# Epsilon as a third triple in the aggregation of layer-norm statistics

**Profiler page.** The page is one execution under the profiler, slowest core; times in us unless marked ns, Lnnn a source line. Parts: engine busy times, 40 slices in busy tenths (PEclk is TensorE's granted clock), DMA queues, the critical chain, the costliest instruction groups (busy, mean ns, idle before and its releaser), DMA issues.

```text
span 2172.4 us, 44933 instructions
## 1 busy us (share of the span) xinstructions
PE 1959.6 (90%) x14885; PEld 1792.2 (82%) x14885; DVE 1643.6 (76%) x5344; ACT 1543.3 (71%) x4018; POOL 1056.8 (49%) x1229
## 2 busy tenths in 40 slices
PE   4999899988999899998999889998999989999756
PEld 3899888978898888988889788988889888898533
DVE  7765878777787877778787777778777787877674
ACT  3776696866879577885868668695777868686363
POOL 2546644455445654456444654446544564455200
PEclk8999999999999999999999999999999999999766
DMA  3201010110001101010101100011110111001011
GB/s 113 93 21 30 6 45 21 58 35 24 26 21 64 30 32 35 26 59 13 45 21 53 40 25 26 21 61 33 32 35 26 40 30 45 21 37 34 21 40 39
DMA packets 69437, 79.98 MB, mean 37 GB/s; under 512 B 4348, under 2 KB 59716, under 8 KB 69188
## 3 DMA queue, kind: packets, MB, share of 16 engines
q1 hardware_dynamic: 68800, 76.58, 11.1%
q10 hardware_dynamic: 388, 0.29, 0.1%
HBM read 68.21 MB, written 8.65 MB: 35 GB/s over the span
## 4 chain that ended last, share of the span: by engine, by line
PE 42%; ACT 26%; DVE 17%; issue 7%; POOL 4%; DMA 1%; ACTq 0%; POOLq 0%; DVEq 0%
PE ps L1435 13%; ACT u L899 7%; PE ps L1454 7%; PE ps L1288 5%; PE ps L1416 3%; PE ps L1469 3%; ACT gf L929 3%; DVE u L1064 3%; ACT L929 3%; ACT z L905 3%; PE ps L1303 2%; PE ps L1375 2%; PE ps L1417 2%; POOL gl L774 2%; ACT gh L941 2%
## 5 line engine op out<-in xcount | busy, mean ns | idle before, releaser
L774 POOL TENSOR_TENSOR gl<-gf,gh 128x512 fp32r<-128x512 f32 x384 | 521.3, 1360 | 536.8 <-ACT gh L941 533.9
L929 ACT ACTIVATE gf<-ps,cols 128x256 f32<-128x256 f32 x768 | 311.8, 482 | 80.0 <-PE ps L1435 78.7
L1435 PE MATMUL ps<-hTh,W1h 128*128 128x256 f32 x1536 | 337.2, 302 | 16.8 <-issue 12.7
L1435 PE MATMUL ps<-hTh,W1l 128*128 128x256 f32 x1536 | 317.6, 289 | 0.0
L1435 PE MATMUL ps<-hTl,W1h 128*128 128x256 f32 x1536 | 317.3, 289 | 0.0
L1454 PE MATMUL ps<-W2h,gh 128*128 128x258 f32 x1536 | 271.8, 300 | 3.3 <-ACT gh L941 1.8
L1435 PEld LDWEIGHTS ps<-hTh,W1h 128*128 128x128 f32 x1536 | 245.2, 197 | 22.9 <-issue 17.3
L1469 PE MATMUL ps<-W2h,gl 128*128 128x258 f32 x1536 | 253.5, 296 | 4.6 <-POOL gl L774 4.6
L1454 PE MATMUL ps<-W2l,gh 128*128 128x258 f32 x1536 | 248.0, 284 | 0.0
L1435 PEld LDWEIGHTS ps<-hTh,W1l 128*128 128x128 f32 x1536 | 245.9, 196 | 0.0
L1435 PEld LDWEIGHTS ps<-hTl,W1h 128*128 128x128 f32 x1536 | 245.5, 196 | 0.2 <-POOL hTl L751 0.2
(11 more groups left out here) (225 smaller groups left out, 4309.9 us busy)
## 6 DMA issues: line engine op xcount, KB each, us to landing
u<-target_rows SPq DMA_DIRECT2D x60, 512.0 KB, 4.1
xc<-in_x_dram SPq DMA_DIRECT2D x64, 128.0 KB, 3.7
xt<-in_x_dram SPq DMA_DIRECT2D x16, 512.0 KB, 4.5
out_dram<-V SPq DMA_DIRECT2D x15, 512.0 KB, 3.2
u<-in_L_gnn_W_dram SPq DMA_DIRECT2D x12, 512.0 KB, 3.8
adjM<-in_adj_dram SPq DMA_DIRECT2D x32, 128.0 KB, 2.2
adjT<-in_adj_dram SPq DMA_DIRECT2D x15, 256.0 KB, 4.0
xc<-target_rows SPq DMA_DIRECT2D x4, 512.0 KB, 4.3
```

The lines of the kernel that those rows point to most:

```text
L774: pool.tensor_tensor(gl[:, (FP * o + p) % NS, :], gf[:, (FP * o + p) % NG, :], gh[:, (FP * o + p) % NS, :].bitcast(F32), ALU.subtract).the ...
L929: i = act.activation(gf[:, (FP * o + p) % NG, c * CM:(c + 1) * CM], ps[:, FF1 + p % 2, c * CM:(c + 1) * CM], ACT.Gelu, bias=b1T[:, l, 2 * ...
L1435: ins = pe.matmul(ps[:, FF1 + p % 2, c % 2 * CM:(c % 2 + 1) * CM], w[:, l, k, c * P:(c + 1) * P], v[s % 2][:, k, :], start=(i == 0 and k = ...
```

**Starting point.**

| what | value |
|---|---|
| median time | 2177.06 us |
| the profiled execution | 2174.12 us, span 2172.4 us |
| busy share PE / DVE / ACT / POOL | 90% / 76% / 71% / 49% |
| chain that ended last: PE / ACT / DVE / issue / POOL | 42% / 26% / 17% / 7% / 4% |
| DVE's waits for `rstd`, by line | 44.4 (z), 23.9 (xc), 5.3 (wh), 4.2 (hT), 2.3 (xc), 0.2 (wx) us |
| granted clock of TensorE, mean | 0.954 |

**Reference program.**

```python
def _layernorm(x, axis=-1, eps=1e-05):
    m = jnp.mean(x, axis=axis, keepdims=True)
    v = jnp.var(x, axis=axis, keepdims=True)
    return (x - m) / jnp.sqrt(v + eps)
...
    h = jnp.maximum(_layernorm(x, axis=-1), 0.0)
    x = x + _L0_gnn_ref(h, adj, ...)      # 3 layers: attention, layer norm, feed-forward, layer norm
    h = jnp.maximum(_layernorm(x, axis=-1), 0.0)
    x = x + _L1_gnn_ref(h, adj, L1_gnn_W, L1_gnn_a)
    h = jnp.maximum(_layernorm(x, axis=-1), 0.0)
    x = x + _L2_gnn_ref(h, adj, L2_gnn_W_proj, L2_gnn_W_att, L2_gnn_b_att)
    h = jnp.maximum(_layernorm(x, axis=-1), 0.0)
    x = x + _L3_gnn_ref(h, adj, L3_gnn_weights, L3_gnn_bias)
```

**Patch.**

`bn_aggr` reads nine numbers in place of six: behind the two triples of a row stands a third, constant one with 0, 0 and 256 times epsilon, written once by VectorE ahead of everything (and for the last group of the tail, whose statistics lie in a reused tile, ahead of its first layer norm). The variance that it gives out holds epsilon. GpSimd's addition, its tile and its semaphores are gone, and the power reads the variance itself. The filler `idleP` now writes two numbers instead of four, in two places. All slots are as they were.

```diff
-        st6 = [sb(f"st6{i}", [P, ng[i], 6])[:, :, :] for i in range(4)]
+        st6 = [sb(f"st6{i}", [P, ng[i], 9])[:, :, :] for i in range(4)]
...
-        for t, w in ((st6, 6), (mv, 2)):
+        for t, w in ((st6, 9), (mv, 2)):
...
-            pool.memset(epsG[:, :], EPS).then_inc(i_pool.sem, 1)
...
-                pool.tensor_tensor(idleP[:, :], mhalf[:, :], mhalf[:, :], ALU.mult)
+                pool.tensor_tensor(idleP[:, 2 * k:2 * k + 2], mhalf[:, 0:2], mhalf[:, 0:2], ALU.mult)
...
-            def rsqrt(i, mv_ready, ve_ready, out_ready, seg, k=1):
+            def rsqrt(i, mv_ready, out_ready, seg, k=1):
 
                 pool.wait_ge(*mv_ready(seg, k))
-                pool.tensor_tensor(ve[i][:, :], mv[i][:, :, 1], epsG[:, 0:ng[i]], ALU.add).then_inc(ve_ready.sem, 1)
-                pool.wait_ge(*ve_ready(seg, k))
-                pool.tensor_tensor(rstd[i][:, :], ve[i][:, :], mhalf[:, 0:ng[i]], ALU.pow).then_inc(out_ready.sem, 1)
+                pool.tensor_tensor(rstd[i][:, :], mv[i][:, :, 1], mhalf[:, 0:ng[i]], ALU.pow).then_inc(out_ready.sem, 1)
...
         def _(dve):
+            def eps_triple(i):
+                dve.memset(st6[i][:, :, 6:8], 0.0)
+                dve.memset(st6[i][:, :, 8:9], D * EPS)
+
+            for i in (N1, N2, N0, work[0].stat):
+                eps_triple(i)
...
-                    ins = dve.bn_stats(st6[i][:, g, :], src(g))
+                    ins = dve.bn_stats(st6[i][:, g, 0:6], src(g))
...
                     if h == N_AT[stage_no - 1]:
+                        if stage_no == 1 and w is work[1]:
+                            eps_triple(w.stat)
```

More of the change, by code:

```diff
@@ L169, in build @@
         mhalf = sb("mhalf", [P, G])
-        epsG = sb("epsG", [P, G])
         idleP = sb("idleP", [P, G])
@@ L207, in build @@
         ng = (GM, G, GM, GM, G)
-        st6 = [sb(f"st6{i}", [P, ng[i], 6])[:, :, :] for i in range(4)]
+        st6 = [sb(f"st6{i}", [P, ng[i], 9])[:, :, :] for i in range(4)]
         mv = [sb(f"mv{i}", [P, ng[i], 2])[:, :, :] for i in range(4)]
-        ve = [sb(f"ve{i}", [P, ng[i]])[:, :] for i in range(4)]
         rstd = [sb(f"rstd{i}", [P, ng[i]])[:, :] for i in range(4)]
@@ L256, in in_main @@
             return a if len(shape) == 2 else a.rearrange("p (a b) -> p a b", a=shape[1])
-        for t, w in ((st6, 6), (mv, 2)):
+        for t, w in ((st6, 9), (mv, 2)):
             t.append(in_main("", [P, G, w]))
-        for t in (ve, rstd):
-            t.append(in_main("", [P, G]))
+        rstd.append(in_main("", [P, G]))
         work = [
@@ L314, in build @@
         ln0_mv = signal("ln0_mv")
-        ln0_ve = signal("ln0_ve")
         ln0_rstd = signal("ln0_rstd")
@@ L331, in build @@
         n1_mv = signal("n1_mv")
-        n1_ve = signal("n1_ve")
         n1_rstd = signal("n1_rstd")
@@ L346, in build @@
         n2_mv = signal("n2_mv")
-        n2_ve = signal("n2_ve")
         n2_rstd = signal("n2_rstd")
@@ L357, in build @@
         for name, earlier in (
-                ("q_bn", n1_bn), ("q_mv", n1_mv), ("q_ve", n1_ve), ("q_rstd", n1_rstd), ("q_z", hn_ready),
+                ("q_bn", n1_bn), ("q_mv", n1_mv), ("q_rstd", n1_rstd), ("q_z", hn_ready),
                 ("q_zT", hnT_filled), ("q_T", hT_ready),
@@ L387, in build @@
             w.q_mv = tail_signal(w, "q_mv", 3)
-            w.q_ve = tail_signal(w, "q_ve", 3)
             w.q_rstd = tail_signal(w, "q_rstd", 3)
@@ L697, in _ @@
             pool.memset(mhalf[:, :], -0.5).then_inc(i_pool.sem, 1)
-            pool.memset(epsG[:, :], EPS).then_inc(i_pool.sem, 1)
-            pool.wait_ge(*i_pool(0, 5))
+            pool.wait_ge(*i_pool(0, 4))
             eyes = [resI[:, k, 2:P + 2] for k in range(LX)]
@@ L704, in _, with carry_waits @@
             pool.wait_ge(*i_ident(0, 2 + LX))
-            def carry_waits():
-                pool.tensor_tensor(idleP[:, :], mhalf[:, :], mhalf[:, :], ALU.mult)
+            def carry_waits(k):
+                pool.tensor_tensor(idleP[:, 2 * k:2 * k + 2], mhalf[:, 0:2], mhalf[:, 0:2], ALU.mult)
             def mask0(c):
@@ L713, in mask0 @@
                     pool.wait_ge(*s_filled(c.before, 1))
-                carry_waits()
+                carry_waits(0)
                 pool.tensor_scalar(neg0[c.s][:, :, :], adjM[:, :, :], 0, MASKED, ALU.is_le,
@@ L720, in mask0 @@
                                    ALU.mult).then_inc(neg0_ready.sem, 1)
-            def rsqrt(i, mv_ready, ve_ready, out_ready, seg, k=1):
+            def rsqrt(i, mv_ready, out_ready, seg, k=1):
                 pool.wait_ge(*mv_ready(seg, k))
-                pool.tensor_tensor(ve[i][:, :], mv[i][:, :, 1], epsG[:, 0:ng[i]], ALU.add).then_inc(ve_ready.sem, 1)
-                pool.wait_ge(*ve_ready(seg, k))
-                pool.tensor_tensor(rstd[i][:, :], ve[i][:, :], mhalf[:, 0:ng[i]], ALU.pow).then_inc(out_ready.sem, 1)
+                pool.tensor_tensor(rstd[i][:, :], mv[i][:, :, 1], mhalf[:, 0:ng[i]], ALU.pow).then_inc(out_ready.sem, 1)
             def main(h, c):
                 if h == M_N2_RS and c.post:
-                    rsqrt(N2, n2_mv, n2_ve, n2_rstd, c.before)
+                    rsqrt(N2, n2_mv, n2_rstd, c.before)
                 if h == M_X1 and c.post and c.new:
@@ L742, in main @@
                 if h == M_LN0_RS and c.new:
-                    rsqrt(N0, ln0_mv, ln0_ve, ln0_rstd, c.n0)
+                    rsqrt(N0, ln0_mv, ln0_rstd, c.n0)
                 if h == M_MASK and c.new:
@@ L746, in main @@
                 if h == M_N1_RS:
-                    rsqrt(N1, n1_mv, n1_ve, n1_rstd, c.n)
+                    rsqrt(N1, n1_mv, n1_rstd, c.n)
                 if h == M_HTL:
@@ L760, in tail @@
                         pool.wait_ge(*w.o_filled(Seg(it, 2, r - 1), 2))
-                    carry_waits()
+                    carry_waits(1)
                     pool.tensor_scalar(w.neg1[:, :, :], w.adjT[:, :, :], 0, MASKED, ALU.is_le,
@@ L765, in tail @@
                     if h == N_RS[stage_no - 1]:
-                        rsqrt(w.stat, w.q_mv, w.q_ve, w.q_rstd, q, stage_no)
+                        rsqrt(w.stat, w.q_mv, w.q_rstd, q, stage_no)
             def ff(h, it, o):
```

**Effect.** The edit hardly moved the run time (-0.36%).

The changed kernel took 2170.11 us (2167.26 to 2171.83, 5 runs) against 2177.06 us (2172.4 to 2180.93, 5 runs): ratio 0.9964, 95% interval 0.9949 to 0.998. Run once more, again against the kernel before (2176.71 us, 12 runs), it took 2168.9 us, ratio 0.9957 (0.9944 to 0.9969).

A forecast was written before the change was run, and what follows sets the result against it. Hand-overs between engines were taken to set the end: 6 to 8 us from 20 to 30 links and 0.8 us from the last three, against about 0.6 us for longer aggregations, gave 6 to 9 us less: 2169 us, between 2153 and 2180.

The forecast's parts named there:

- The bottleneck: Whole span: hand-overs between engines set the end, though TensorE is busy for 90%; the last-ending chain gives it only 42%.
- off the path: VectorE's waits for the power: 69 would give 19 us if each shortened the end, but fewer do.
- the three links at the very end: Last layer-norm links, where nothing else runs: shortening them adds 0.8 us to the saving.
- The sum over links: Layer-norm links between VectorE and GpSimd: some 20 to 30 count, each 0.28 us shorter, making 6 to 8 us.
- the chain of waits: The waits between engines that end last: TensorE 42%, ScalarE 26%, VectorE 17%, GpSimd 4%; few powers lie on it.
- The way to the other side: GpSimd's subtractions and VectorE's next work shift and collide, costing some 8 us more than links give: 2185 us; slower 0.14.
- The forecast's 76 us: GpSimd's gain over 272 links at 0.28 us each, most of it idle time moved.
- The price of the third triple: VectorE's 628 aggregations: 5 ns more each, 3 us in all, about 0.6 us of it on the chain.

**Why the prediction was right, and which of its steps were not.**

**The main cause** of the 7 us (2177.06 to 2170.11 us, ratio 0.9964) is what was forecast: GpSimd's additions are gone from the links between VectorE's statistics and their use. With additions of zero put back into all 272 links and the rest of the change kept, the kernel took 2178.43 us, 1.0019 of the time before; so 0.55% of the time, 12 us, hangs on them. With the additions made on GpSimd behind each link, where nobody waits for them, it took 0.9984: the shorter link itself counts, without GpSimd's freed time, for 0.35% (1.0019 - 0.9984) of this.

**The bottleneck** was named rightly: hand-overs between engines set the end. VectorE's waits for the power fell from 80.3 to 54.5 us, and only about 7 us came off the time: most of the waiting that went was off the path, as the forecast said. Part of it turned into longer waits elsewhere: those for ScalarE ahead of one small copy grew by 12.8 us and those for TensorE ahead of `V` by 4.0 us against the kernel before, but by 5.8 and 3.6 us against the kernel with additions put back into all links. VectorE's wait for the three links at the very end fell from 4.2 to 3.4 us, by the 0.8 us that was put for them.

**The sum over links was the wrong model.** The forecast took 20 to 30 links on the chain of waits at 0.28 us each, as if each saved its own part. With only the tail's 48 links short the kernel took 0.9955 of the time before, with only the other 224 short 0.9957, with both 0.9964 and, measured again, 0.9957. Either part alone brings the whole gain, which separate parts that add up can't do. That the sum's 6 to 8 us agree with the 7 us measured is luck.

**What carries the gain to the end was not foreseen, and is shown only in part.** TensorE's stalls did not shrink in all: its wait for VectorE's tile `wh` ahead of the scores grew from 34.8 to 42.2 us, and between the two traces its idle time grew by 3.4 us. What shrank there is its busy time, by 5.7 us for the same instructions, and less of the time is spent at 1.2 GHz: the mean granted clock is 0.9542 for the kernel before and 0.9613 for the changed one on the same chip. That is of the size of the gain: among 33 runs of the kernel before, the nine with a clock up to 0.953 took 2178.3 us on average and the twelve with 0.956 or more 2173.5 us, 4.8 us for a clock 0.006 higher. But the clock is not all of it: on a second chip the kernel before had 0.9551, all links long 0.9524, and the two halves 0.9586 and 0.9585, so that the halves, with half the rise, gained as much. No run changed the clock alone, so whether it carries the gain or follows from the shorter waits stays open. The Trainium skill ("TensorE: Matmul & The Clock Gate", section "HAM oscillation — how this bites in real kernels") says of one matmul kernel that waits between its bursts of matmuls bring the clock down, so that the next burst starts at the lower clock. The trace agrees on the cost, with 31 matmuls in 5 us at a mean clock of 0.66 against 43 at 1.00; but the stall ahead of both was 2.04 us, and why the clock falls behind one and not behind the other no run here settles.

**The way to the other side was real.** The forecast's counter-case was that GpSimd's and VectorE's work falls at other moments and collides, for some 8 us. It does: VectorE's comparisons of `adjT` and its normalisation of `xc` stand behind GpSimd's instructions (101.7 to 106.9 us and 26.1 to 30.9 us busy in the whole kernel), in the group looked at the stretch ahead of `wh` takes 18.2 us in place of 17.2 us, and TensorE's wait for it grows by 7.4 us in all. With either kind of link short alone the same wait is 32 us, and with all short but the additions made behind the powers 31.1 us. What it costs at the end is not shown: the halves without it took 0.9955 and 0.9957, the changed kernel with it 0.9964 and 0.9957, and the kernel with the additions behind the powers, without it, 0.9984.

**GpSimd's busy time fell by 54 us.** The forecast's 76 us held 0.08 us of hand-over for each link, which is not busy time; its 0.20 us of work for each of 272 links would be 54 us. That these agree is chance: the additions had taken 68.9 us (those of two numbers 265 ns on average, with a median near 196), and without them the powers grew by 17.7 us and the fillers by 6.1 us (some of which runs beside the powers). With additions put back into all links both went back.

**The price of the third triple** was sized at 5 ns for each aggregation, 3 us of VectorE in all; it measured 7 ns on average (159 to 166 ns) and 4.6 us. VectorE's busy time as a whole rose by 5.7 us in one trace of the changed kernel and by 2.1 us in the other, and the collisions are in these. With the triple left out beside short links the ratio was 0.9966: no cost that can be measured, where 0.6 us was put, too little for these runs to tell. Why all links long with nine numbers took 0.19% more than the kernel before stays open, as long links with six numbers and a filler of two were not run.

**What to carry to other kernels.**

A step taken out of a link that crosses engines can pay although most of the waiting that it takes away does not reach the end; but don't add the links up, as here either half of them brought all of it. Where the engines run in fixed orders, look after such a change for the one recurring stall that grew (here 1.0 us, six times) and for the instructions that got longer without having changed: they show which two engines now stand in each other's way. Whether that costs time at the end is another question, which takes a run without it. Weigh a gain of half a per cent by medians of many runs and by the granted clock of each, since two single profiles lay 2.3 us apart where the medians lay 7 us.

**What was not expected of the hardware.**

- An aggregation of nine numbers takes 153 ns against 150 ns for six (medians of 628), 166 against 159 ns on average. That a triple with a count of 0 enters with its third number alone, as the kernel has it, no run here measures.
- On GpSimd a power of 128x2 numbers takes 0.71 us and an addition 0.2 us, but the same power took 1.91 us beside VectorE's comparisons; removing the addition lengthened the powers from 737 to 816 ns on average, and putting it back made them 737 ns again.
- Among 33 runs of the unchanged kernel the time goes with the granted clock: 2178.3 us on average in the nine at 0.949 to 0.953, 2173.5 us in the twelve at 0.956 to 0.960.
